# Second layer's expert tiles: the output side follows two units behind the first matmuls instead of three

**Profile.** The page is one execution under the profiler, slowest core; times in us unless marked ns, Lnnn a source line. Parts: engine busy times, 40 slices in busy tenths (PEclk is TensorE's granted clock), DMA queues, the critical chain, the costliest instruction groups (busy, mean ns, idle before and its releaser), DMA issues.

```text
span 784.3 us, 14435 instructions
## 1 busy us (share of the span) xinstructions
PE 673.3 (86%) x4254; PEld 513.8 (66%) x4254; DVE 531.6 (68%) x1309; ACT 490.4 (63%) x1267; POOL 282.1 (36%) x267
## 2 busy tenths in 40 slices
PE   3699898979779999999989999899999986689980
PEld 1355454566567777876867777668778766589870
DVE  3366766547598878779786765885874655557653
ACT  5244343556658888987877785675776713457662
POOL 3120301002032333215005873867645341715451
PEclk9999999999979999999999999999999997979995
DMA  7868564199952221023000231432100036759925
GB/s 213 247 193 265 158 189 127 38 188 182 167 181 81 81 81 73 7 80 111 0 1 1 86 129 45 154 110 80 58 8 22 1 134 220 283 206 337 355 101 161
DMA packets 56404, 101.06 MB, mean 129 GB/s; under 512 B 7916, under 2 KB 34928, under 8 KB 51472
## 3 DMA queue, kind: packets, MB, share of 16 engines
q1 hardware_dynamic: 33728, 81.04, 31.5%
q10 hardware_dynamic: 20112, 14.95, 10.1%
q0 software_dynamic: 2496, 4.24, 1.6%
HBM read 69.95 MB, written 31.16 MB: 129 GB/s over the span
## 4 chain that ended last, share of the span: by engine, by line
PE 56%; DVE 17%; DMA 10%; issue 9%; ACT 3%; SPq 2%; POOL 1%; ACTq 1%; DVEq 0%; POOLq 0%
PE bank L641 9%; PE bank L643 8%; PE bank L642 8%; PE bank L691 4%; DMA y<-slots 4%; PE bank L732 3%; PE bank L1508 3%; PE bank L1509 3%; PE bank L1510 3%; DVE hl__x L1571 3%; PE bank L714 2%; DVE xn L320 2%; PE bank L1012 2%; DMA gate__x<-gate_rows 1%; PE bank L1028 1%
## 5 line engine op out<-in xcount | busy, mean ns | idle before, releaser
L1571 DVE TENSOR_TENSOR hl__x<-h__x,hh__x 128x512 fp32r<-128x512 f32 x144 | 116.9, 828 | 36.7 <-ACT hh__x L1560 35.1
L1558 ACT ACTIVATE h__x<-bank,b 128x512 f32<-128x512 f32 x144 | 99.2, 689 | 51.1 <-PE bank L643 30.9
L1560 ACT ACTIVATE hh__x<-bank,b 128x512 fp32r<-128x512 f32 x144 | 98.0, 681 | 0.0
L787 ACT ACTIVATE p<-bank,negmax 128x128 f32<-128x128 f32 x256 | 90.2, 373 | 5.7 <-DVE negmax L841 5.7
L818 POOL TENSOR_TENSOR p<-p,rtotal 128x512 f32<-128x512 f32 x64 | 66.4, 1042 | 64.2 <-DVE rtotal L848 64.1
L315 POOL TENSOR_TENSOR rstd<-veps,minus_half 128x4 f32<-128x4 f32 x16 | 17.2, 1074 | 184.1 <-DVE veps L309 184.1
L1112 ACT ACTIVATE pt<-bank 128x512 f32<-128x512 f32 x64 | 38.3, 598 | 66.9 <-PE bank L1030 66.8
L663 ACT ACTIVATE k_hi<-bank 128x512 fp32r<-128x512 f32 x64 | 38.2, 599 | 65.6 <-PE bank L643 64.0
L1201 DVE TENSOR_REDUCE negmax_b<-bank 128x4 f32<-128x512 f32 x64 | 43.9, 687 | 46.7 <-PE bank L1012 46.5
L1433 POOL TENSOR_TENSOR w_both<-w_raw,zeros 128x512 fp32r<-128x512 f32 x18 | 26.2, 1456 | 131.7 <-PE bank L1510 93.1
L841 DVE TENSOR_REDUCE negmax<-bank 128x4 f32<-128x512 f32 x64 | 44.0, 688 | 43.6 <-PE bank L643 43.1
(11 more groups left out here) (232 smaller groups left out, 1877.2 us busy)
## 6 DMA issues: line engine op xcount, KB each, us to landing
halves<-w_split SPq DMA_DIRECT2D x13, 1088.0 KB, 7.4
w_both<-w_split SPq DMA_DIRECT2D x10, 1088.0 KB
w_split<-w_both SPq DMA_DIRECT2D x8, 1088.0 KB, 5.0
slots<-blank ACTq DMA_DIRECT2D x1, 8450.0 KB, 67.8
gate__x<-gate_rows SPq DMA_DIRECT2D x7, 1024.0 KB, 4.6
w_raw<-in_w SPq DMA_DIRECT2D x9, 512.0 KB, 3.8
dense_q<-stack SPq DMA_DIRECT2D x16, 256.0 KB, 3.1
dense_k<-stack SPq DMA_DIRECT2D x8, 512.0 KB, 4.5
```

The lines of the kernel that those rows point to most:

```text
L787: ins = act.activation(A.p[n % SLOTS][:, tile(j)], bank[n % 2][:, tile(j)], ACT.Exp, bias=negmax[:, col:col + 1], scale=1.0, accum_out=tot ...
L1558: act.activation(X.h[r][:, :], bank[r][:, :], ACT.Gelu, bias=bias).then_inc(X.acted, 1)
L1560: act.activation(X.h_hi[r][:, :], bank[r][:, :], ACT.Gelu, bias=bias).then_inc(X.hi_done, 1)
L1571: v.tensor_tensor(X.h_lo[r][:, :], X.h[r][:, :], X.h_hi[r][:, :].bitcast(F32), ALU.subtract).then_inc(X.lo_done, 1)
```

**Old kernel.**

- median of 3 runs: 781.48 us (779.75 to 785.04)
- profiled execution: 786.09 us, span 784.3 us
- PE busy: 673.3 us, 86%
- DVE busy: 531.6 us, 68%
- ACT busy: 490.4 us, 63%
- POOL busy: 282.1 us, 36%
- SiLU (L1828) x69: 26.4 us, mean 382 ns
- product (L1889) x69: 29.2 us, mean 423 ns
- high half (L1835) x69: 28.1 us, mean 407 ns
- low half (L1896) x69: 28.6 us, mean 414 ns

**Task.**

```python
def _L1_ffn_ref(x, Wg, W1, W2, W3):
    xt = x.reshape(B * S, D)                       # 2048 x 128
    scores = xt @ Wg.T
    topk_scores, topk_idx = jax.lax.top_k(scores, 2)
    gate = jax.nn.silu(jnp.einsum('td,ehd->teh', xt, W1))
    up = jnp.einsum('td,ehd->teh', xt, W2)
    y = jnp.einsum('teh,edh->ted', gate * up, W3)
    onehot = jax.nn.one_hot(topk_idx, E, dtype=x.dtype)
    w = jnp.einsum('tke,tk->te', onehot, topk_scores)
    out = jnp.einsum('te,ted->td', w, y)
    return out.reshape(B, S, D)
...
x = x + _L1_ffn_ref(_layernorm(x, axis=-1), ...)
```

**Modification.** The tensor engine's loop issues the output matmuls of unit j - 2 behind the first matmuls of unit j, where it was unit j - 3. The turning of a finished tile moves from step 7 to step 6 after the tile's first unit. ScalarE's copy of the tile's sum moves from step 6 to step 5, and its copy ahead of the scatter from step 8 to step 7. The first layer keeps LAG = 3.

```diff
 LAG = 3
+LAG1 = 2
...
@@ sparse_tensor
-                for j in range(X.nb * i0, X.nb * i1 + LAG + 2):
+                for j in range(X.nb * i0, X.nb * i1 + LAG1 + 2):
                     if j < X.nb * i1:
                         up(j)
-                    if X.nb * i0 <= j - LAG < X.nb * i1:
-                        down(j - LAG)
+                    if X.nb * i0 <= j - LAG1 < X.nb * i1:
+                        down(j - LAG1)
                     if j % X.nb == 0 and j // X.nb + 2 < i1:
                         turn_rows(j // X.nb + 2)
-                    if j - 7 >= X.nb * i0 and (j - 7) % X.nb == 0:
-                        turn_out((j - 7) // X.nb)
+                    if j - 6 >= X.nb * i0 and (j - 6) % X.nb == 0:
+                        turn_out((j - 6) // X.nb)
@@ sparse_scalar
-                for j in range(X.nb * i0, X.nb * i1 + LAG + 3):
+                for j in range(X.nb * i0, X.nb * i1 + LAG1 + 3):
                     if j < X.nb * i1:
                         silu(j)
                     if X.nb * i0 < j <= X.nb * i1:
                         high(j - 1)
                     if j % X.nb == 1 and j // X.nb + 2 < i1:
                         x_high(j // X.nb + 2)
-                    if j % X.nb == 0 and X.nb * i0 <= j - 6 < X.nb * i1:
-                        copy_out((j - 6) // X.nb)
-                    if j % X.nb == 2 and X.nb * i0 <= j - 8 < X.nb * i1:
-                        ready((j - 8) // X.nb)
+                    if j % X.nb == 2 and X.nb * i0 <= j - 5 < X.nb * i1:
+                        copy_out((j - 5) // X.nb)
+                    if j % X.nb == 1 and X.nb * i0 <= j - 7 < X.nb * i1:
+                        ready((j - 7) // X.nb)
```

**Predicted.** TensorE was taken as the limit in the last stage, with the DMA share at 0.95 to 1.00 beside it. +7 - 4 - 0.5 - 0.5 = +2 us on 781.5 us gave 783.5 us, range 777 to 790 us.

**Effect.** New time over old: 1.0134, so slower.

| | before | after |
|---|---|---|
| median | 780.76 us (4 runs, 779.75 to 785.04) | 792.97 us (4 runs, 791.87 to 799.09) |
| profiled execution | 786.09 us, span 784.3 us | 792.05 us, span 790.2 us |
| PE busy | 673.3 us | 678.1 us |
| DVE / ACT busy | 531.6 / 490.4 us | 531.2 / 489.7 us |
| POOL busy | 282.1 us | 283.8 us |

The ratio is 1.0134, with a 95% interval of 1.0086 to 1.0181. The execution profiled of before was the slowest of its kernel: its last residual add of the second attention starts at 646.80 us, that of after at 641.57 us. So the two spans differ by only 5.9 us, and the stages behind that add have to be compared: 137.5 us before (784.3 - 646.80), 148.6 us after (790.2 - 641.57), 11.1 us more.

A forecast was written before the change was run, and what follows sets the result against it.

The forecast's parts named there:

- TensorE would stall once in each tile: Last part, each tile: one exposed gap of about 0.4 us, 3.6 us becoming about 4.0 us, 7 us over 18 tiles.
- the waits for rows would go: Last part: about 4 us that TensorE loses to rows landing late should go at a slower pace.
- the start and the end would each save 0.5 us: Last part: sooner free weights save 0.5 us at its start; one ScalarE copy and output set leaving the chain, 0.5 us.
- the first five tiles were taken to lose nothing: Tiles 0 to 4: no loss counted; the +7 us covered only the 18 tiles of the last part.

**Why the prediction was wrong: two stalls, one undersized and one left out.**

**The main cause.** With the output matmuls two units behind, TensorE reaches them before VectorE has made the low half that they read. Letting the two matmuls that need only the high half run first, and waiting for the low half only ahead of the third, with all else as in the changed kernel, brought the time to 0.9989 of the kernel before (0.9957 to 1.0021), where the change itself took 1.0134 (1.0086 to 1.0181). Putting the turning and both ScalarE copies back to their old steps, with the output matmuls left two units behind, stayed at 1.0142 (1.0087 to 1.0198). So the loss is the wait for the low half, not the moved copies. It falls in two parts of the work: a lag of two in the last 18 tiles alone took 1.0043 of the kernel before (1.0016 to 1.0071), in the first five tiles alone 1.0058 (1.0020 to 1.0095).

**That TensorE would stall once in each tile: right; the size was too small.** The prediction took 1.4 us from the end of a unit's first matmuls to the low half of the unit before, against 1.05 us of work, and estimated a gap of 0.4 us and tiles of 4.0 us. Measured: 4.24 us against 3.64 us, a gap of 0.60 us. The durations were right: from the output set at 714.66 to the low half's end at 716.02 are 1.36 us. Left out was the way back to TensorE: the next matmul starts at 716.17, 0.15 us behind that end, so the distance is 1.51 us and TensorE, ready at 715.71, loses 0.46 us (0.34 us in the next tile; about these two values take turns). The first matmul of an output set that had to wait then takes a step of 0.19 to 0.20 us instead of 0.12 us. That holds too for the second output set of a tile, which comes just as its low half is there: the set at 713.07, 0.15 us behind the end of its low half (712.92), has a step of 0.19 us. From 711.93 to 716.17 these are 0.46 + 0.07 + 0.07 us, the 0.60 us but for shifts of under 0.1 us at the transposes.

What made the low half late was the order of the work and not its amount. The unit whose low half ends at 716.02 had its product at 714.10. ScalarE had been idle for 0.90 us when it began the next unit's SiLU at 714.86, and its program rounds a unit's high half only behind that SiLU; VectorE makes the low half only behind the next unit's product. No run changed that order.

The Trainium skill, page "Perfetto Trace Analysis", section "Tensor Engine Instruction (MATMUL, LD_WEIGHTS)", says that the end that a profile gives for a matmul is estimated and that the semaphore update becomes visible after the write is acknowledged. This trace fits that: the matmul that starts at 714.54 for 0.28 us ends by the profile at 714.82, and the SiLU that waits for it starts at 714.86. So the distance between two starts is the number to use for a chain that crosses engines.

**That the waits for rows would go: right.** From tile 5 to tile 20 the output sets are 58.6 us apart before (695.00 to 753.60), where 15 tiles of 3.64 us make 54.6 us: 4.0 us of waits for DMA. After, the same distance is 63.5 us, which is 15 tiles of 4.24 us: nothing is waited for but the low half. So these 15 tiles lose 9.0 us and give 4.0 us back. The prediction had 7 for all 18 tiles, and 4. It put the 4 us down to the slower pace; the fetches are also issued one unit sooner, and no run separates the two. How much comes back varies: in a second trace of the kernel before, the same stretch took 56.7 us, 2.1 us of waits.

**That the start and the end would each save 0.5 us: wrong.** What the start did is told below: it lost. The end saved nothing. The scatters of the last three tiles, six of them, stand in a row on GpSimd, 1.27 to 1.39 us apart, and they set it. The copy ahead of the first of these tiles starts at 760.14 before and at 766.04 after, and the outputs are read 9.8 and 10.0 us behind it. That copy was to leave the chain of waits and is still in it.

**The step that failed most: the first five tiles were taken to lose nothing.** The sum counted only the 18 tiles of the last part, and even a saving ahead of them, as the weights come free one unit sooner. From the attention's last residual add to the landing of tile 5's rows, the three traces with a lag of three there took 40.5, 42.1 and 42.3 us, the four with a lag of two and the old order of output matmuls 45.3 to 47.1 us. The weights of tile 8, whose fetch stands ahead of those rows, wait for tile 3's output matmuls, so the pace of these tiles is on the path. There the stall of the last part comes with two of its own kind:

- While VectorE plans the tiles, TensorE has six first matmuls fewer in hand before it must wait: its wait grew from 2.1 us to 2.6 to 3.0 us. In the 3 us behind it the granted clock stayed at 1.00 in all three traces with a lag of three and was 0.50 to 0.63 in these four with a lag of two. In the kernel before, TensorE made 25 matmuls there at 2.4 GHz; in the changed kernel 14, at 1.2 GHz; 11 fewer at 0.12 us are about 1.3 us, an estimate. The Trainium skill, page "TensorE: Matmul & The Clock Gate", section "HAM oscillation — how this bites in real kernels", describes such a case: a wait between bursts of matmuls puts TensorE back to its lower clock. These traces agree, with shorter waits: the page's case has waits for DMA of about 3 to 5 us, and here the clock fell behind waits of 2.6 to 3.0 us.
- At the start of these tiles TensorE runs at 1.2 GHz in every trace. With a lag of two it waits there 0.65 us ahead of the first output set, where it is at work throughout in the two traces with a lag of three whose clock is as low then. The clock rose 21 to 22 us behind the residual add; with a lag of three it rose after 14 us once and after 18 us twice. That the 0.65 us wait delays the rise fits these seven traces, but no run isolates it. In the kernel with the high half first the clock rose after 13 us, ahead of any output matmul, so part of this is chance.

**The sum.** First part +6.2 us and last part +5.1 us in the first pair of traces make 11.3 us, against 12.2 us between the medians. The prediction had +2 us, with about +2.5 us of it in the last part. A lag of two in one part at a time gives 3.4 + 4.6 = 8.0 us, somewhat less than both together (1.0120 and 1.0134 in two comparisons, 9.4 and 10.5 us of the 785 us and 781 us beside them), within what the intervals allow.

**Open:** how the first part's 5 us divide between the stalls themselves and the lower clock. With the high half first the clock fell behind the planning too (0.64), and yet the first part took 42.4 us; but there it had also risen earliest, so that trace does not separate them either.

**What to carry to other kernels.**

The lag between two stages of a software pipeline must cover the whole chain from one engine back to it, starts to starts, with the hand-over at each crossing; here 1.51 us of chain stood against 1.05 us of work, and the lag of three had room to spare. Shortening a lag below that costs time in every iteration, and in each part of the kernel that uses it, so look also at the short first part, where other work delays the same chain. If a shorter lag is wanted, first order the consumer's instructions by when their inputs are ready: letting two matmuls run ahead of the wait was worth the whole loss, though even so the lag of two gained nothing measurable over three. And look at what an engine does ahead of the late step: here ScalarE was idle while the work that TensorE would wait for was ready to be done, behind another unit's in its order. Doing it first is a way that no run here tried.

**What the runs showed of the hardware.**

- A wait of TensorE of 2.1 us left its clock at 2.4 GHz in three traces; one of 2.6 to 3.0 us was followed by 1.2 GHz in five. In the kernel with the high half first a wait of 2.8 us (to 671.47) was followed by matmuls still 0.12 us apart until 672.88, and 0.21 us apart from then on (672.88, 673.09, 673.31): the fall can come over a microsecond behind the wait.
- The first matmul behind a wait of TensorE takes a step of 0.19 to 0.23 us at full clock, where 0.12 us is usual. So does the first one behind a pair of transposes, without any wait (in the kernel before 0.20 us, 713.46 to 713.66).
- From the end of VectorE's low half to the output matmul that waited for it are 0.14 to 0.15 us in the kernels that wait for both halves ahead of the first output matmul, and 0.05 to 0.06 us in the one that waits for the low half alone, ahead of the third. Why is not shown.
- GpSimd's scatters follow each other at 1.27 us at the closest, and six of them in a row set the end of the stage, 1.27 to 1.39 us apart.
